# Graph network kernel: first layer norm batched and moved between the low halves, its scaling on ScalarE, x loaded later

### Which function is being tuned?

```python
# layer 0: quantised graph product
support_q = act_quant(relu(act_quant(x) @ weight_quant(w0)))
x = layernorm(x + adj @ support_q * scales)
# layer 1: degree-normalised symmetric adjacency
A = (adj + adj.T) * 0.5 + eye;  dinv = A.sum(1) ** -0.5
x = layernorm(x + adj @ (dinv[:, None] * A * dinv[None, :]) @ x)
# layers 2 and 3: graph attention with an MLP, then masked attention
```

### What was edited?

Layer norm 0 is taken apart. VectorE only adds the residual into `r_x` and takes mean and variance of a tile (`ln0_stats`); the reciprocal roots are made for tiles 0 to 5 at once, later for 6 to 10 (`ln0_scale`), and ScalarE applies them (`ln0_apply`). `ln0_stats` alternates with the low halves of the symmetric matrix (`sym_lo`). The support tiles' relu moves from VectorE to ScalarE (`sup_relu`). The quantised layer 0 weights lie in `r_x` instead of `r_xs`, so the load of x waits for the end of the support product, and the first four row stripes of adj no longer do; the loads of wq and wk stand behind all row stripes.

```diff
--- before.py
+++ after.py
@@ -101,6 +101,9 @@
         sig2 = sb("sig2", [P, 2])
         back2 = sb("back2", [P, 2])
         es = sb("es", [P, H, T])
+        es_flat = es[:].rearrange("p h t -> p (h t)")
+        ln_mv = es_flat[:, 0:2 * T].rearrange("p (t c) -> p t c", c=2)
+        ln_tmp = es_flat[:, 2 * T:7 * T].rearrange("p (n t) -> p n t", n=5)
         es_pair = sb("es_pair", [P, 2 * T])
         ed = sb("ed", [P, 2, H])
         nmax = sb("nmax", [P, 2])
@@ -119,7 +122,7 @@
 
         at_raw = r_s[:].rearrange("p t c i -> p t (c i)").bitcast(F32)
         q = r_xs[:, 0]
-        wlev = r_xs[:, 1].rearrange("p t d -> p (t d)").bitcast(F32)[:, 0:KD * D]
+        wlev = r_x[:].rearrange("p t d -> p (t d)")[:, 0:KD * D]
         wk3 = wlev.rearrange("p (k d) -> p k d", k=KD)
         xTf = r_y[:].rearrange("p c t d -> p (c t d)").bitcast(F32)[:, 0:KD * NP]
         xT3 = xTf.rearrange("p (k i) -> p k i", k=KD)
@@ -225,6 +228,7 @@
         at_diag, s_hi, s_lo = sem("at_diag"), sem("s_hi"), sem("s_lo")
         sym_landed = [sem(f"sym_landed{b}") for b in range(4)]
         aq_done, aq_read, x1_ready = sem("aq_done"), sem("aq_read"), sem("x1_ready")
+        relu_ready, cq_ready, ln0_ready, ln0_sum = sem("relu_ready"), sem("cq_ready"), sem("ln0_ready"), sem("ln0_sum")
         xs_hi, xs_lo = sem("xs_hi"), sem("xs_lo")
         sx_done, y_hi, y_lo = sem("sx_done"), sem("y_hi"), sem("y_lo")
         ay_done, ay_read, x2_ready = sem("ay_done"), sem("ay_read"), sem("x2_ready")
@@ -275,6 +279,7 @@
         FIRST = 4
         AQ_BANK = (2, 3, 4, 5, 6, 7, 0, 1, 2, 3, 4)
         ASUM_ACT = 7
+        LN_A = 6
 
         block = ctx.enter_context(nc.Block())
 
@@ -327,25 +332,21 @@
                 sp.dma_start(xT3[:, k, :], xT[k * P:(k + 1) * P, :]).then_inc(ld_xT[k], 16)
             for g, (a, b) in enumerate(GROUPS):
                 sp.dma_start(at_raw[:, a:b, :], adjT.rearrange("(t p) i -> p t i", p=P)[:, a:b, :]).then_inc(ld_at[g], 16)
-            sp.dma_start(r_x[:], x.rearrange("(t p) d -> p t d", p=P)).then_inc(ld_x, 16)
-
-
             def nat(t):
                 if t >= 4:
                     sp.wait_ge(s_lo, t - 3)
                 sp.dma_start(nat_buf[t % 4], adj[t * P:(t + 1) * P, :]).then_inc(ld_nat[t % 4], 16)
 
-            nat(0)
-            nat(1)
+            for t in range(4):
+                nat(t)
             for col, bias, n in ((0, b1, 2), (2, b2, 1), (3, b3, 2), (5, bq, KD), (9, bk, KD)):
                 sp.dma_start(bcol[:, col:col + n], bias).then_inc(ld_b, 16)
             sp.wait_ge(sup_done, T)
-            nat(2)
-            nat(3)
+            sp.dma_start(r_x[:], x.rearrange("(t p) d -> p t d", p=P)).then_inc(ld_x, 16)
+            for t in range(4, T):
+                nat(t)
             for dst, src in ((wq_n, wq), (wk_n, wk)):
                 sp.dma_start(dst, src.rearrange("(k p) d -> p k d", p=P)).then_inc(ld_qk, 16)
-            for t in range(4, T):
-                nat(t)
 
 
             for n in range(KD + 1):
@@ -476,16 +477,31 @@
                 nc.scalar.activation(xT3[:, k, :], xT3[:, k, :], ACT.Copy, bias=-ROUND).then_inc(xq_ready, 1)
 
 
+            def sup_relu(t):
+                act.wait_ge(sup_done, t + 1)
+                if t >= 2:
+                    act.wait_ge(q_ready, t - 1)
+                nc.scalar.activation(pre[:, t % 2, :], ps[:, SUP_BANK[t % 4], :], ACT.Relu,
+                                     scale=c(C_Q)).then_inc(relu_ready, 1)
+
             for g, (a, b) in enumerate(GROUPS):
                 act.wait_ge(ld_at[g], 16)
                 for t in range(a, min(b, ASUM_ACT)):
                     nc.scalar.activation(r_at[:, 1, t, :], at_raw[:, t, :], ACT.Abs,
                                          accum_out=asum[:, t:t + 1]).then_inc(asum_ready, 1)
+                if g == 1:
+                    act.wait_ge(cq_ready, 1)
+                    sup_relu(0)
+                    sup_relu(1)
+                if g == 2:
+                    sup_relu(2)
             act.wait_ge(sig_ready, 1)
             for t in range(T):
                 nc.scalar.activation(r_at[:, 0, t, :], at_raw[:, t, :], ACT.Copy, scale=c(SIG)).then_inc(at_hi, 1)
-
-            for t in range(T):
+                if t + 3 < T:
+                    sup_relu(t + 3)
+
+            def sym_hi(t):
                 act.wait_ge(sym_landed[t % 4], 16 * (t // 4 + 1))
                 nc.scalar.activation(r_s[:, t, 0, :], nat_buf[t % 4], ACT.Copy, scale=c(SIGH),
                                      accum_out=dcol[:, t:t + 1]).then_inc(s_hi, 1)
@@ -502,21 +518,31 @@
                 else:
                     nc.scalar.activation(fold[:], src[:, 0:KD + 1], ACT.Copy).then_inc(fold_ready, 1)
 
-            act.wait_ge(aq_done, T)
-            act.wait_ge(deg_ready, 1)
+            def ln0_apply(t):
+                nc.scalar.activation(r_x[:, t, :], r_x[:, t, :], ACT.Identity, scale=ln_tmp[:, 0, t:t + 1],
+                                     bias=ln_tmp[:, 4, t:t + 1]).then_inc(x1_ready, 1)
 
             def x1_hi(t):
                 act.wait_ge(x1_ready, t + 1)
                 nc.scalar.activation(r_xs[:, 0, t, :], r_x[:, t, :], ACT.Copy,
                                      scale=dcol[:, t:t + 1]).then_inc(xs_hi, 1)
 
-            for t in range(6):
+            for t in range(T - 1):
+                sym_hi(t)
+            act.wait_ge(ln0_ready, 1)
+            for t in range(LN_A):
+                ln0_apply(t)
+            sym_hi(T - 1)
+            act.wait_ge(aq_done, T)
+            act.wait_ge(deg_ready, 1)
+            for t in range(LN_A):
                 x1_hi(t)
             fold_out(0)
-            for t in range(6, 9):
-                x1_hi(t)
+            act.wait_ge(ln0_ready, 2)
+            for t in range(LN_A, T):
+                ln0_apply(t)
             fold_out(1)
-            for t in range(9, T):
+            for t in range(LN_A, T):
                 x1_hi(t)
             for n in range(2, FOLDS):
                 fold_out(n)
@@ -757,15 +783,12 @@
             ch(v.tensor_scalar(c(C_Q), scs[:, 2:3], 1.0 / X_LEVELS, None, ALU.mult))
             ch(v.tensor_scalar(c(TMP), scs[:, 1:2], 1.0 / W_LEVELS, c(C_Q), ALU.mult, ALU.mult))
             ch(v.reciprocal(rv[:, 4:5], scs[:, 3:4]))
-            ch(v.tensor_scalar(c(C_Q), c(TMP), rv[:, 4:5], None, ALU.mult))
+            v.tensor_scalar(c(C_Q), c(TMP), rv[:, 4:5], None, ALU.mult).then_inc(cq_ready, 1)
 
             def quantise(t):
 
                 b = t % 2
-                dve.wait_ge(sup_done, t + 1)
-                if t >= 2:
-                    dve.wait_ge(q_ready, t - 1)
-                ch(v.tensor_scalar(pre[:, b, :], ps[:, SUP_BANK[t % 4], :], c(C_Q), 0.0, ALU.mult, ALU.max))
+                dve.wait_ge(relu_ready, t + 1)
                 ch(v.tensor_scalar(pre[:, b, :], pre[:, b, :], 1.0, X_LEVELS, ALU.min, ALU.mult))
                 v.tensor_scalar(q[:, t, :], pre[:, b, :], ROUND, ROUND, ALU.add, ALU.subtract).then_inc(q_ready, 1)
 
@@ -814,11 +837,6 @@
                     quantise(t + Q_AHEAD)
             dve.wait_ge(q_ready, T)
 
-            for t in range(T):
-                dve.wait_ge(s_hi, t + 1)
-                v.scalar_tensor_tensor(out=r_s[:, t, 1, :], in0=nat_buf[t % 4], scalar=c(SIGH), in1=r_s[:, t, 0, :],
-                                       op0=ALU.mult, op1=ALU.subtract).then_inc(s_lo, 1)
-
             LN_CHAINED = 3 + 7
 
             def layer_norm(ch, t, b, dst=None):
@@ -831,32 +849,59 @@
                 return v.tensor_scalar(r_x[:, t, :] if dst is None else dst, pre[:, b, :], mv[:, 0:1], rv[:, 2:3],
                                        ALU.subtract, ALU.mult)
 
-            dve.wait_ge(ld_x, 16)
-
-            ch = Chain(dve, dve_d)
-            dve.wait_ge(s_lo, T)
-            ch(v.tensor_scalar(dtmp[:, 0], dcol[:], c(RSIG), 1e-30, ALU.mult, ALU.max))
-            rsqrt(ch, dtmp[:, 1], dtmp[:, 0], dtmp[:, 2], dtmp[:, 3])
-            ch(v.tensor_scalar(dtmp[:, 2], dcol[:], 0.0, X_SCALE / RSQRT_GAIN, ALU.is_gt, ALU.mult))
-            ch(v.tensor_tensor(dcol[:], dtmp[:, 2], dtmp[:, 1], ALU.mult))
-            ch(v.tensor_scalar(ycol[:], dcol[:], c(CY), None, ALU.mult))
-            v.memset(junk[:], 0.0).then_inc(deg_ready, 1)
-
-            def ln0(t):
+            def sym_lo(t):
+                dve.wait_ge(s_hi, t + 1)
+                v.scalar_tensor_tensor(out=r_s[:, t, 1, :], in0=nat_buf[t % 4], scalar=c(SIGH), in1=r_s[:, t, 0, :],
+                                       op0=ALU.mult, op1=ALU.subtract).then_inc(s_lo, 1)
+
+            def degrees(ch):
+                dve.wait_ge(s_lo, T)
+                ch(v.tensor_scalar(dtmp[:, 0], dcol[:], c(RSIG), 1e-30, ALU.mult, ALU.max))
+                rsqrt(ch, dtmp[:, 1], dtmp[:, 0], dtmp[:, 2], dtmp[:, 3])
+                ch(v.tensor_scalar(dtmp[:, 2], dcol[:], 0.0, X_SCALE / RSQRT_GAIN, ALU.is_gt, ALU.mult))
+                ch(v.tensor_tensor(dcol[:], dtmp[:, 2], dtmp[:, 1], ALU.mult))
```

(38 more changed lines are left out.)

### What does the profiler show before the change?

One profiled execution on the slowest core, in us unless ns is written; L12 is line 12 of the kernel. 1 busy time (PEld: TensorE's weight loads), 2 busy tenths in 40 slices (PEclk: granted clock), 3 DMA queues, 4 the chain that ended last, 5 costly groups with the idle time before them and its releaser, 6 DMA issues.

```text
span 1024.3 us, 16064 instructions
## 1 busy us (share of the span) xinstructions
PE 932.9 (91%) x6107; PEld 636.4 (62%) x6107; DVE 734.7 (72%) x1438; ACT 404.9 (40%) x400; POOL 47.5 (5%) x46
## 2 busy tenths in 40 slices
PE   2998196999999968999999999999899899999994
PEld 1443043444444537999999999999454566556541
DVE  5893587331554559999999999996679457777674
ACT  4732221000211215777777777777532131211210
POOL 0101100000000034000000000000000000000000
PEclk9999596999999996999999999999999999999996
DMA  9879502000512041000000000001000001112110
GB/s 369 289 195 275 152 12 92 1 0 1 171 61 81 27 133 48 28 2 29 29 1 28 27 0 27 0 0 41 14 0 1 3 27 52 62 37 75 38 48 16
DMA packets 18939, 63.76 MB, mean 62 GB/s; under 512 B 2299, under 2 KB 3195, under 8 KB 18894
## 3 DMA queue, kind: packets, MB, share of 16 engines
q1 hardware_dynamic: 17310, 55.22, 15.0%
q0 software_dynamic: 1584, 7.93, 3.9%
HBM read 51.35 MB, written 3.87 MB: 54 GB/s over the span
## 4 chain that ended last, share of the span: by engine, by line
PE 73%; DVE 14%; issue 6%; DMA 4%; ACT 2%; POOL 0%; DVEq 0%; POOLq 0%; ACTq 0%
PE ps L1360 21%; PE ps L1288 19%; PE ps L1237 16%; PE ps L1373 10%; DMA r_xs<-r_s 2%; PE ps L1403 2%; DVE bns L826 2%; PE ps L1504 1%; PE ps L1210 1%; DVE r_x L831 1%; DVE rv L719 1%; DVE pre L847 1%; PE ps L1426 1%; PE ps L1262 1%; DMA r_xs<-in_w_dram 1%
## 5 line engine op out<-in xcount | busy, mean ns | idle before, releaser
L1360 PE MATMUL ps<-r_s,r_st 128*128 (+1 forms) x1936 | 228.1, 274 | 0.0
L1360 PEld LDWEIGHTS ps<-r_s,r_st 128*128 128x128 f32 x1936 | 225.4, 194 | 0.0
L996 DVE SCALAR_TENSOR_TENSOR r_at<-r_at,es_pair 128x1354 f32<-128x1354 f32 x88 | 147.2, 1672 | 9.9 <-ACT r_at L587 3.9
L575 ACT ACTIVATE r_st<-ps 128x1408 f32<-128x1408 f32 x88 | 118.3, 1344 | 81.3 <-PE ps L1373 81.3
L999 DVE CUSTOM_DVE_ANT_0 r_at<-r_at,r_s 128x1354 f32<-128x1354 f32 x88 | 140.6, 1598 | 3.8
L1288 PE MATMUL ps<-r_y,r_s 128*128 (+3 forms) x924 | 107.1, 277 | 0.8 <-DVE r_s L1111 0.8
L1288 PEld LDWEIGHTS ps<-r_y,r_s 128*128 128x128 f16 x924 | 69.0, 98 | 38.1 <-DVE r_s L1111 1.0
L1288 PE MATMUL ps<-r_at 128*128 128x512 f16 x363 | 82.6, 387 | 3.1 <-DVE r_at L1141 3.1
L1237 PE MATMUL ps<-r_xs,r_s 128*128 128x512 f16 x363 | 81.2, 388 | 0.0
L1237 PE MATMUL ps<-r_y,r_at 128*128 128x512 f16 x363 | 80.0, 379 | 0.0
L1373 PE MATMUL ps<-ident,r_at 128*128 128x128 f32 x484 | 62.6, 280 | 9.2 <-ACT r_at L587 9.2
(11 more groups left out here) (225 smaller groups left out, 1058.7 us busy)
## 6 DMA issues: line engine op xcount, KB each, us to landing
r_st<-in_adj_dram SPq DMA_DIRECT2D x22, 677.0 KB, 4.0
r_s<-in_adjT_dram SPq DMA_DIRECT2D x3, 2112.0 KB, 19.2
r_at<-e_dst_rows SPq DMA_DIRECT2D x8, 677.0 KB, 3.8
r_st<-in_adj_dram SPq DMA_DIRECT2D x6, 704.0 KB, 8.0
r_st<-r_s POOLq DMA_DIRECT2D x6, 704.0 KB, 7.5
r_xs<-in_adj_dram SPq DMA_DIRECT2D x5, 704.0 KB, 5.6
r_xs<-r_s POOLq DMA_DIRECT2D x5, 704.0 KB, 11.3
r_y<-in_xT_dram SPq DMA_DIRECT2D x4, 704.0 KB, 8.2
```

The lines of the kernel that those rows point to most:

```text
L575: nc.scalar.activation(PT[:, s % 2, :], ps[:, b:b + 3, :].rearrange("p b i -> p (b i)")[:, 0:NP], ACT.Copy).then_inc(pt_ready, 1)
L996: ch(v.scalar_tensor_tensor(out=G[:, b, :], in0=drow[:, hh, 0, :], scalar=es_pair[:, s:s + 1], in1=drow[:, hh, 1, :], op0=ALU.add, op1=ALU ...
L1360: last = mm(ps[:, bank, c0:c0 + HW], PT[:, s % 2, bass.ts(j, P)], Wh[:, j, bass.ts(h, 1), :].rearrange("p h d -> p (h d)"), start=(j == 0) ...
```

### How fast was the old version?

| | us |
|---|---|
| median of 3 runs (lowest to highest) | 1023.59 (1021.04 to 1026.13) |
| profiled execution, its own time | 1026.07 |
| its span in the profile | 1024.3 |
| TensorE busy | 932.9 (91%) |
| VectorE busy | 734.7 (72%) |
| ScalarE busy | 404.9 (40%) |
| granted TensorE clock, mean | 0.961 |

### What happened to the run time?

Change in run time: -2.4%.

| | before | after |
|---|---|---|
| median (lowest to highest), 4 runs each, us | 1023.04 (1021.04 to 1026.13) | 998.59 (994.84 to 1001.83) |
| ratio, 95% interval | | 0.9757 (0.9714 to 0.9800) |
| span in the profile, us | 1024.3 | 996.3 |
| start of product 1 in the profile, us | 177.1 | 152.2 |
| from there to the end, us | 847.2 | 844.1 |

Executions of every kernel come in a faster and a slower state, and all times, intervals and ratios here are of the faster one. The time lies within the range given, with a gain of 24.5 us where 32 were forecast. The start of product 1 (the first matmul of the product that needs the whole of layer norm 0) moved by 24.9 us; what lies behind it became 3.1 us shorter.

The account below looks back on a forecast made before the run. TensorE, held up by VectorE's order, was to do 44.6 us of tiles and folds from 99.2 us, ending at 143.8; product 1 then starts at 144 to 146 us, gaining 32 us: 991 us, range 983 to 1002.

Parts of the forecast that it names:

- the range given: Whole kernel: 991 us forecast, 983 to 1002 us as the range; chance of faster 0.95.
- 32 were forecast: Whole kernel: 32 us gained by the earlier start of product 1.
- TensorE's wait would go whole: Before tile 8 of layer 0: TensorE's 25.3 us wait for a bank vanishes, as VectorE reads banks early.
- the later stages would keep the gain: Behind the start of product 1: work is unchanged, TensorE's or VectorE's own chain, so it should keep the 32 us.
- the folds would wait 2 us for ScalarE: Folds ahead of product 1: ScalarE's passes, high halves and moves leave the last fold waiting perhaps 2 us.
- a risk of 35 us: Requeued loads: were x or the row stripes 35 us late, the kernel would take 1030 us; chance of slower 0.03.
- the last high half of the symmetric matrix would be made at 115 us: ScalarE ahead of the folds: last high half at 115 us; low half, degrees and last statistics until about 123 us.
- the forecast of 144 to 146: First product of layer 1: starts at 144 to 146 us, where it started at 177 us before.
- a warmer clock: TensorE's tiles and folds ahead of product 1: a warmer clock gives back one or two us.

### Why was the prediction right, and what it mis-sized?

The main cause of the gain is that VectorE reads the PSUM banks of layer 0 early. Before, tiles 8 to 10 of layer 0 waited for banks that VectorE read only behind the last low half of the symmetric matrix and the degrees, and TensorE stood for 25.3 us. In the changed kernel the seven tiles 4 to 10 run without a break (154 matmuls from 80.8 to 114.2 us). With this order undone and the batched norm kept (ScalarE's last high half then had to come ahead of its scaling passes), the hole came back with 30.4 us, product 1 (the first product of layer 1) started at 169.0 us instead of 152.2, and the profiled span was 1014.2 us instead of 996.3.

How much the order is worth depends on the norm. Four kernels have the changed loads:

| start of product 1, us | norm whole on VectorE | norm batched, applied by ScalarE |
|---|---|---|
| banks read late | 182.6 | 169.0 |
| banks read early | 152.9 | 152.2 |

Beside the whole norm the early reads gain 29.6 us, beside the batched one 16.8; the batched norm gains 13.6 us beside late reads and 0.7 beside early ones. The kernel of 182.6 us also has the relu of the support tiles still on VectorE; no run moved the relu alone, so its part is not shown.

**That TensorE's wait would go whole: right.** It went, and product 1 started 24.9 us earlier (177.1 to 152.2 us). These 24.9 us are the 33.7 us of TensorE's waits of before and 3.3 us by which its matmuls took less, minus 11.4 us of a new wait and 0.7 us by which it came later to tile 4 (80.8 instead of 80.1 us; its support product now stood 0.5 us for VectorE's quantised tiles). From there to the end the kernel took 847.2 us before and 844.1 us after: the forecast that the later stages would keep the gain was right too.

**That the folds would wait 2 us for ScalarE: wrong, they wait 11.4 us, and for a load.** Of the steps that missed, this one cost most. The change queues wq and wk behind all row stripes. They are issued at 104.6 and 105.1 us, and wk releases the folds at 125.6 us, though TensorE is ready at 114.2. The prediction named the new queue only as a risk of 35 us and gave it no term in the sum. With nothing but these two loads moved ahead of the stripes 4 to 10, product 1 started at 148.1 us, 4.0 us earlier, and TensorE waited 10.5 us for ScalarE ahead of a later fold. So the wait for ScalarE, too, is much longer than 2 us; in the changed kernel that for wk covers it.

**That the last high half of the symmetric matrix would be made at 115 us: wrong, it is made at 125.3 us, later than the 117.6 us of before.** The forecast took the 2 us of waiting from it. Three things make it late. The loads: put on the kernel before alone, they moved it from 117.6 to 123.6 us. VectorE's order: the stripes' buffers are freed by its low halves, and these now stand behind statistics and the batched reciprocal roots. With the changed loads kept and this order undone, the last stripe was issued at 102.1 us instead of 104.3, and its high half made at 123.5 us; with the order kept and all loads put back, the last stripe was issued at 105.8 us, where the kernel before issues it at 101.9. And ScalarE's order: it has six scaling passes (4.3 us) ahead of that high half, on which the degrees and thus all high halves of x hang. With all loads put back the high half was still made at 123.8 us; with the high half put first as well, it came at 120.8 us and product 1 at 145.0 us.

That start lies inside the forecast of 144 to 146, but two misses cancel in it: TensorE still waited 6.7 us for ScalarE where 2 were forecast, and from tile 4 on its matmuls took 5.9 us less than before, where a warmer clock was to give one or two.

So the 7.1 us between 152.17 and 145.03 us are 4.0 for the late wq and wk, 0.4 for the rest of the loads (x's place among them), and 2.7 for the order of ScalarE's passes. They come from one trace each, and the 0.4 is not clear of the spread between traces. The delay by VectorE's order is in all of these kernels; the one run that undid it brought the late reads back with it.

**The loads as a help: none.** The changed loads alone, on the kernel before, made product 1 start 5.5 us later (182.6 us) and the profiled span 3.9 us longer (1028.2 us); the timed ratio, 1.0172 (1.0081 to 1.0263), points the same way. That the 2.8 MB of x left the start of the kernel freed nothing there, since TensorE's support product began at 20.8 us in both kernels; it moved x into the stretch from 61 to 77 us.

```profile
61.00:77.00 16.00, 16.00 (x75) 7.25 (x74) 15.65 (x20) 0.73 (x1) 1.71 (x2) 1.00 0.91 263
77.00:99.00 22.00, 22.00 (x104) 9.87 (x101) 8.07 (x5) 5.92 (x9) 3.42 (x4) 1.00 1.04 282
99.00:120.00 21.00, 0.25 (x2) 0.00 (x0) 7.59 (x5) 7.39 (x10) 2.58 (x3) 0.62 0.87 223
```

These are stretches of the kernel before: from:to us, length, then busy us of TensorE's matmuls, its weight loads, VectorE, ScalarE and GpSimd, then granted clock, DMA share and GB/s. The same stretches of the kernel after:

```profile
61.00:77.00 16.00, 16.00 (x74) 7.16 (x73) 15.69 (x20) 10.58 (x12) 0.00 (x0) 1.00 1.00 269
77.00:99.00 22.00, 22.00 (x104) 9.94 (x103) 15.40 (x26) 3.36 (x5) 3.42 (x4) 1.00 1.00 250
99.00:120.00 21.00, 15.23 (x71) 6.70 (x69) 12.40 (x29) 4.83 (x7) 2.58 (x3) 0.93 0.97 251
```

The DMA engines were full from 77 to 99 us before already (share 1.04). After, they are full from 61 to 120 us (1.00, 1.00, 0.97), so what is queued late there arrives late. Two issuers work in this stretch, SyncE's loads and GpSimd's adding transfers of the stripes, and the latter took a median of 11.1 us to land in `r_st` after the change, 7.5 us before. The Trainium skill, "DMA: Bandwidth & Descriptors", section "Issuing engines are not separate DMA queues", says that transfers started by different engines run on the same 16 DMA engines and interleave. The trace agrees as far as it goes: on the kernel before with only SyncE's loads changed, the adding transfers into `r_st` took a median of 10.6 us.

**The batched norm: no visible worth beside early reads.** With the norm done whole per tile on VectorE again, but the reads still early, product 1 started at 152.9 us, 0.7 us later. Both kernels wait for wk until 125.6 and 126.3 us, which hides the difference; the high halves of x started 3.5 us later (135.0 against 131.5 us). What the batching is worth with wk in time was not run and stays open.

**That a warmer clock would give back one or two us: it gave 3.3.** From tile 4 to product 1, its waits taken out, TensorE took 63.3 us before and 60.0 us after for the same matmuls. Without the wait for wk it would have been more. Between 99.3 and 124.5 us, with TensorE idle, the granted clock was 0.60 before. After, the wait for wk has 0.63, and the folds behind it run at 0.84: the 32 matmuls that took 13.9 us at a clock of 1.00 take 16.6 us.

```profile
114.30:125.60 11.30, 0.00 (x0) 0.00 (x0) 6.44 (x10) 7.54 (x11) 0.00 (x0) 0.63 0.98 253
125.60:142.20 16.60, 16.59 (x33) 7.00 (x34) 13.36 (x39) 11.98 (x20) 0.00 (x0) 0.84 0.09 33
```

These are stretches of the kernel after, in the same columns. The 2.7 us are a second price of the late wk, beside the wait. What gains is the folds behind, which stood behind waits for ScalarE before: 3.6 us instead of 5.9 for the eight matmuls of the fifth fold, at a granted clock of 1.00 instead of 0.60.

The Trainium skill, "TensorE: Matmul & The Clock Gate", section "Wait — 56ns, not 53.3ns?", gives 215.7 ns from start to start for 512 columns at 2.4 GHz. The trace agrees: 33.40 us for the 154 matmuls of tiles 4 to 10, at a granted clock of 1.00, are 217 ns each.

### What carries over to other kernels?

When TensorE waits for PSUM banks, look at where the reader of the banks has those reads in its program before asking how costly the read is: here the order was worth 29.6 us of start with the norm as it was, and a cheaper norm 13.6 us without the order, but 0.7 us behind it. When work is moved on an in-order engine, write down for each transfer what frees its buffer and what now stands ahead of that, and follow the last one through; here its high half came 7.7 us later instead of the 2.6 us earlier that were forecast. A load that is moved to the end of a full DMA stretch to make room for others must still be checked against the new, earlier time at which it is wanted.

### What did the runs show of the hardware that was not expected?

One MB of wk, issued at 105.1 us into a stretch with a DMA share of 0.97, released its reader only at 125.6 us, 20.5 us later; issued at 62.6 us in the kernel before it took 18.6 us, which cost nothing, as nothing waited for it. And an idle time of 11.4 us on TensorE cost 2.7 us more in the matmuls behind it (granted clock 0.84).
